# AdaLN block with stacked-part attention: other slots for all units, one DMA for the shift rows, another prologue, and a last batch that ends by token halves

## The diff under test

All slot tables have other numbers. The tables of the last two batches differ from the others; the very last batch ends by two halves of 256 tokens with functions of their own, some of its copies, the relu and the square on VectorE. `shift_turn` stands at slot 16 and not 18, the row maxima's chain on GpSimd ahead of it at 10 and not 12, and the shift rows go in one DMA and not three. Within a slot TensorE takes the first pass's tile ahead of the second pass's. In the prologue, x of batch 0 is loaded in two halves on two queues, the first ahead of all else; the six condition products are parted in two and four; the gate products leave the prologue and become four spare units in slots 26 to 29, with their copies one slot later; GpSimd issues three of the first K stack's DMAs and norms batch 1; and TensorE runs products of ones (`keep_busy`) that nothing reads. The stacks' DRAM buffer is doubled.

```diff
-MT_AT = 18
+MT_AT = 16
+SHIFT_AT = 14
 PV_AT = (36, 40, 44)
-COPY_AT = 45
+CHAIN_AT = 10
+MASK_AT = (31, 35, 36, 40)
+COPY_AT = 44
...
-    "V0": (10, 13), "V1": (34, 37), "OB0": (63,), "OB1": (89,), "WO": (93, 94, 97, 98),
-    "H2T": (110,), "KT": (117, 118), "R": (121, 122), "KV": (127, 129),
+    "V1": (30, 34), "OB0": (63,), "OB1": (90,), "WO": (93, 94, 94, 98), "H2T": (110,), "KT": (116, 117),
+    "R": (123, 127), "KV": (135, 137),
...
+LATE_PE = {
+    "OB1": (90,), "WO": (95, 96, 97, 97), "H2T": (104,), "KT": (107, 107), "R": (109, 110), "KV": (109, 110),
+}
...
+FIN_PE = {
+    "pv_a": -3, "pv_b": 0, "turn_0": 1, "ob_0": 3, "pv_c": 2, "wo_0": 3, "turn_1": 3, "wo_1": 4, "ob_1": 4,
+    "wo_2": 4, "wo_3": 4, "h2_0": 8, "keys_0": 8, "h2_1": 8, "r_0": 9, "keys_1": 10, "kv_0": 12, "r_1": 13,
+    "kv_1": 19,
+}
...
+GATE_AT = 26
+GATES = 4
+MAKE_GATES_AT = 18
...
             def load_shifts(gg):
                 b, pg = divmod(gg, STEPS)
                 sp.wait_ge(st_read, st_seq["MT", gg] + 1)
-                n = GH * TT
-                for i in range(PARTS):
-                    sp.dma_start(q_stack[STACK + i:STACK + i + 1, pg, :, :].rearrange("o h (q n) -> o (h q) n", n=P),
-                                 shift_T[i * n:(i + 1) * n, pg % 2, :]).then_inc(shift_loaded[pg], 16)
+                sp.dma_start(q_stack[STACK:SHIFTED, pg, :, :].rearrange("i h (q n) -> i (h q) n", n=P),
+                             shift_T[:, pg % 2, :]).then_inc(shift_loaded[pg], 16)
...
-            load_x(0)
+            sp.dma_start(x_in[:, 0:2, :], x[0].rearrange("(t p) c -> p t c", p=P)[:, 0:2, :]).then_inc(x_first[0], 16)
+            sp.dma_start(cond_wm[:, :], cond_mod).then_inc(s_cond, 16)
...
+            for hf in range(2):
+                sp.wait_ge(y_half, hf + 1)
+                sp.dma_start(out[B - 1].rearrange("(t p) c -> p t c", p=P)[:, tiles_of(hf), :],
+                             y[:, tiles_of(hf), :]).then_inc(stored, 16)
...
+            def mixed_keys(ps, lo, hi):
+
+                for now in (1, 0):
+                    last = nc.tensor.matmul(ps[:, lo:hi], lhsT=w_mixed[:, 1, now, :], rhs=h2T[:, lo + now:hi + now],
+                                            start=now == 1, stop=now == 0)
+                return last
...
+            def keep_busy(n):
+
+                for _ in range(n):
+                    nc.tensor.matmul(sq_bank[2][:, :], lhsT=ones_row[:, 0:P], rhs=ones_row[:, :], start=True, stop=True)
...
+            pe.wait_ge(s_ones_row, 1)
+            keep_busy(10)
             pe.wait_ge(s_silu, 1)
-            for i, j in enumerate((0, 1, 3, 4, 2, 5)):
-                last = nc.tensor.matmul(cond_bank[:, i * B:(i + 1) * B], lhsT=wm[:, j * C:(j + 1) * C],
-                                        rhs=silu_c[:, :], start=True, stop=True)
-            last.then_inc(s_setup_pe, 1)
+            condition(cond_bank, ((0, 0), (1, 1)), 2)
             pe.wait_ge(s_const, 1)
             spare_unit("HT", 0, 0)
+            condition(gate_bank, ((2, 3), (3, 4), (4, 2), (5, 5)), 0)
             for u in QK:
                 spare_unit(u, 0, 0)
                 spare_unit(u, 0, 1)
-            gate_units()
+            keep_busy(18)
             for S in range(END + 1):
+                if S < UNITS * B:
+                    p1_tile(S)
                 if 0 <= S - LAG < UNITS * B:
                     p2_tile(S - LAG)
...
+                if 0 <= S - GATE_AT < GATES:
+                    gate_unit(S - GATE_AT)
...
+            def half_h2T(hf):
+                act.wait_ge(h2_half, hf + 1)
...
+                nc.scalar.activation(h2T[:, 1 + hf * HALF:1 + (hf + 1) * HALF], turn_bank[:, cols_of(hf)], ACT.Identity,
+                                     bias=mod_T[:, 2, B - 1:B], scale=mod_T[:, 3, B - 1:B]).then_inc(h2T_half, 1)
...
             mid_part("Q0", 0)
             mid_part("K0", 0)
+            first_stack(act, 0, 1, (1, 2), s_first_k[0])
             hi_part("Q1", 0)
-            first_stack(act, 0, 1, s_first_k)
+            mid_part("Q1", 0)
             hi_part("K1", 0)
-            first_stack(act, 1, 1, s_first_k)
-            mid_part("Q1", 0)
+            first_stack(act, 1, 1, (1, 2), s_first_k[1])
             mid_part("K1", 0)
-            gate_reads()
...
             inverse_std(0, 0)
+            first_stack(pool, 0, 1, (0,), s_first_k_high)
             low_part("Q1", 0)
+            inverse_std(0, 1)
             low_part("K1", 0)
-            nc.gpsimd.memset(v_ones[:, :, :, HD:VW], 1.0).then_inc(s_ones, 1)
-            inverse_std(0, 1)
+            norm_second()
             for S in range(END + 1):
-                if group_due(SLOTS, S) is not None:
-                    shift_rows(group_due(SLOTS, S))
...
+                if group_due(CHAIN_AT, S) is not None:
+                    shift_rows(group_due(CHAIN_AT, S))
```

More of the change, by code:

```diff
@@ L86, in build, with plan, due, fin_due @@
     PROB = KB[TT]
[L88 to L96, removed]
+    def plan(table, late, last):
+        first = {u: at for u, at in table.items() if u not in late and (u not in ENDS)}
+        return [table] * (B - 2) + [{**first, **late}, {**first, **last}]
+    PE_PLAN = plan(PE_AT, LATE_PE, {})
+    ACT_PLAN = plan({u: at for u, at in ACT_AT.items()}, LATE_ACT, {})
+    ACT_PLAN[B - 1].pop("OB0")
+    DVE_PLAN = plan(DVE_AT, LATE_DVE, LAST_DVE)
+    POOL_PLAN = plan(POOL_AT, LATE_POOL, LAST_POOL)
+    SP_PLAN = plan(SP_AT, LATE_SP, LAST_SP)
+    def due(tables, S):
+        for b in range(B):
+            for u, at in tables[b].items():
+                for i, off in enumerate(at if isinstance(at, tuple) else (at,)):
+                    if S - off == UNITS * b:
+                        yield u, b, i
+    def fin_due(table, S):
+        return [(step[:-2], step[-1]) for step, at in table.items() if FIN + at == S]
+    def group_due(off, S, ends={}):
+        for back, at in ends.items():
+            if at is not None and S - at == SLOTS * (GROUPS - back):
+                return GROUPS - back
         gg, r = divmod(S - off, SLOTS)
-        return gg if r == 0 and 0 <= gg < GROUPS else None
+        return gg if r == 0 and 0 <= gg < GROUPS and GROUPS - gg not in ends else None
+    def pieces_of(ends, i):
+        return {back: at[i] for back, at in ends.items()}
     st_seq, sq_seq = {}, {}
@@ L109, in build @@
             sq_seq["p1", S] = len(sq_seq)
-        if group_due(OT_AT, S) is not None:
-            sq_seq["OT", group_due(OT_AT, S)] = len(sq_seq)
-    spare_seq = [(u, b) for S in range(END + 1) for u, b, i in due(PE_AT, S) if i == len(PE_AT[u]) - 1]
+        if group_due(OT_AT, S, OT_END) is not None:
+            sq_seq["OT", group_due(OT_AT, S, OT_END)] = len(sq_seq)
+    spare_seq = []
+    for S in range(END + 1):
+        spare_seq += [(u, b) for u, b, i in due(PE_PLAN, S) if i == len(PE_PLAN[b][u]) - 1]
+        if 0 <= S - GATE_AT < GATES:
+            spare_seq.append(("gate", S - GATE_AT))
     spare_no = {ub: i for i, ub in enumerate(spare_seq)}
@@ L210, in build @@
         stacked = [sem(f"stacked{g}") for g in range(STEPS)]
+        x_first = [sem(f"x_first{i}") for i in range(2)]
         x_loaded = sem("x_loaded")
         xres_loaded = sem("xres_loaded")
+        norm_first = sem("norm_first")
         norm_done = sem("norm_done")
@@ L254, in bank_of, with first_stack @@
             return START_BANK[u] if at_start(u, b) else spare[spare_no[u, b] % 2]
-        def first_stack(eng, g, i, seen):
+        def first_stack(eng, g, i, which_parts, seen):
             u, stack, which = (("Q0", q_stack, Q_PARTS), ("K0", k_stack, K_PARTS))[i]
-            for part, done in enumerate((hi_done[u], mid_done[u], lo_done[u])):
-                eng.wait_ge(done, 1)
+            for part in which_parts:
+                eng.wait_ge((hi_done[u], mid_done[u], lo_done[u])[part], 1)
                 for s in range(len(which)):
@@ L497, in spare_unit, with gate_unit @@
                     last.then_inc(ready[u], 1)
[L499 to L505, removed]
+            def gate_unit(n):
+                if n == 0:
+                    pe.wait_ge(s_gate_T, 1)
+                spare_bank_free("gate", n)
+                for i in range(4):
+                    last = nc.tensor.matmul(bank_of("gate", n)[:, i * C:(i + 1) * C], lhsT=gate_wide[:, 4 * n + i, :],
+                                            rhs=ident_f[:, :], start=True, stop=True)
+                last.then_inc(s_gate_units, 1)
@@ new lines, in half_turn, with half_ob @@
+            def half_turn(hf):
+                pe.wait_ge(out_half, hf + 1)
+                pe.wait_ge(sq_read, len(sq_seq))
+                for i in range(TT)[tiles_of(hf)]:
+                    last = nc.tensor.transpose(turn_bank[:, i * P:(i + 1) * P], out_t[:, i * P:(i + 1) * P],
+                                               ident_f[:, :])
+                last.then_inc(turned_half, 1)
+            def half_ob(hf):
+                pe.wait_ge(o_tok_half, hf + 1)
```

(161 more changed lines are left out.)

399 lines of the change are left out of this document (308 added, 91 removed), and 4 rows, old and new, of tables (ACT_AT, PE_AT).

## The program it belongs to

```python
mod = (_silu(L0_c) @ L0_wmod).reshape(L0_c.shape[0], 6, 1, -1)
sa, ca, ga, sb, cb, gb = (mod[:, 0], mod[:, 1], mod[:, 2], mod[:, 3], mod[:, 4], mod[:, 5])
ga = (2 * (ga >= 0) - 1) * jnp.maximum(jnp.abs(ga), 0.25)
gb = (2 * (gb >= 0) - 1) * jnp.maximum(jnp.abs(gb), 0.25)
h = _layernorm(x, axis=-1) * (1 + ca) + sa
x = x + ga * _L0_attn_ref(h, L0_attn_Wq, L0_attn_Wk, L0_attn_Wv, L0_attn_Wo)
h = _layernorm(x, axis=-1) * (1 + cb) + sb
x = x + gb * _L0_ffn_ref(h, L0_ffn_W_r, L0_ffn_W_k, L0_ffn_W_v, L0_ffn_mu_r, L0_ffn_mu_k)
```

## Baseline

| what | value |
|---|---|
| time before, median of 3 runs | 478.09 us (473.01 to 484.62) |
| the profiled execution's own time | 472.46 us |
| its span in the trace | 470.7 us |
| PE (TensorE matmul) busy | 392.4 us, 83% |
| DVE (VectorE) busy | 351.0 us, 75% |
| ACT (ScalarE) busy | 290.9 us, 62% |
| POOL (GpSimd) busy | 198.4 us, 42% |
| granted TensorE clock, mean | 0.952 |
| DMA | 57.23 MB, 122 GB/s |

### Its profile

The page is one execution under the profiler, slowest core; times in us unless marked ns, Lnnn a source line. Parts: engine busy times, 40 slices in busy tenths (PEclk is TensorE's granted clock), DMA queues, the critical chain, the costliest instruction groups (busy, mean ns, idle before and its releaser), DMA issues. The chain is left out here.

```text
span 470.7 us, 9338 instructions
## 1 busy us (share of the span) xinstructions
PE 392.4 (83%) x2924; PEld 226.2 (48%) x2924; DVE 351.0 (75%) x1362; ACT 290.9 (62%) x598; POOL 198.4 (42%) x393
## 2 busy tenths in 40 slices
PE   3476879998979879998799979998999898998844
PEld 2363433543545545554455545555555454554433
DVE  2469785884988787888788879888888788884132
ACT  1232665873758666876577756866687667777512
POOL 3032343452553643454454543465445534345220
PEclk9979797997999998999999999999999999999886
DMA  4593446433442543434533553344443551200000
GB/s 144 90 204 136 148 139 162 137 130 136 121 155 84 187 142 111 136 113 146 193 106 116 165 166 104 125 157 155 132 136 116 169 168 68 70 25 25 0 22 24
DMA packets 48796, 57.23 MB, mean 122 GB/s; under 512 B 5691, under 2 KB 42603, under 8 KB 48747
## 3 DMA queue, kind: packets, MB, share of 16 engines
q1 hardware_dynamic: 47643, 55.44, 36.9%
q10 hardware_dynamic: 1104, 1.18, 1.6%
HBM read 28.91 MB, written 25.69 MB: 116 GB/s over the span
## 5 line engine op out<-in xcount | busy, mean ns | idle before, releaser
L704 DVE CUSTOM_DVE_ANT_0 sq<-sq,causal 128x256 f32<-128x256 f32 (+3 forms) x512 | 243.6, 509 | 66.8 <-PE sq L398 58.6
L543 ACT ACTIVATE probs<-st 128x384 f32<-128x384 f32 (+1 forms) x384 | 197.9, 530 | 110.0 <-PE st L363 108.0
L363 PE MATMUL st<-q_stack,k_stack 99*128 99x128 bf16 (+3 forms) x512 | 137.9, 311 | 34.8 <-DMA q_stack<-shift_T 25.4
L398 PE MATMUL sq<-k_stack,q_stack 96*128 96x256 bf16 (+3 forms) x512 | 136.1, 307 | 6.4 <-DVE max_row L704 6.2
L879 POOL TENSOR_SCALAR_AFFINE_SELECT probs<-probs 128x512 f32<-128x512 f32 x128 | 79.8, 638 | 81.5 <-ACT probs L543 81.4
L363 PEld LDWEIGHTS st<-q_stack,k_stack 99*128 99x128 bf16 x512 | 47.0, 99 | 114.7 <-ACT probs L543 58.9
L423 PE MATMUL po<-probs,v_ones 128*32 128x512 f32 (+3 forms) x1024 | 91.4, 452 | 0.0
L704 DVE DVE_READ_ACCUMULATOR2_ANT max_row<- 128x1 f32 x512 | 71.6, 140 | 0.0
L398 PEld LDWEIGHTS sq<-k_stack,q_stack 96*128 96x128 bf16 x512 | 45.2, 99 | 23.6 <-issue 8.5
L891 POOL TENSOR_TENSOR parts<-rest,parts 128x512 bf16<-128x512 f32 x30 | 34.8, 1161 | 49.0 <-ACT parts L600 49.0
L423 PEld LDWEIGHTS po<-probs,v_ones 128*32 128x32 f32 x1024 | 23.5, 109 | 31.4 <-issue 24.6
(11 more groups left out here) (93 smaller groups left out, 421.9 us busy)
## 6 DMA issues: line engine op xcount, KB each, us to landing
stacks_dram<-parts SPq DMA_DIRECT2D x30, 384.0 KB, 2.8
q_stack<-stacks_dram SPq DMA_DIRECT2D x30, 384.0 KB
k_stack<-stacks_dram SPq DMA_DIRECT2D x30, 384.0 KB
stacks_dram<-parts SPq DMA_DIRECT2D x30, 256.0 KB, 3.1
stacks_dram<-parts SPq DMA_DIRECT2D x30, 128.0 KB, 3.0
x_in<-in_x_dram SPq DMA_DIRECT2D x8, 256.0 KB, 8.6
x_res<-in_x_dram SPq DMA_DIRECT2D x8, 256.0 KB, 4.5
out_dram<-y SPq DMA_DIRECT2D x8, 256.0 KB, 4.5
```

Of the source, the lines that this page charges most:

```text
L363: last = nc.tensor.matmul(st_bank[n % ST][:, at:at + N - kb * P], lhsT=k_stack[0:SHIFTED, pg, h, kb * P:(kb + 1) * P], rhs=q_stack[0:SHIFT ...
L398: last = nc.tensor.matmul(sq_bank[n % SQ][:, at:end], lhsT=q_stack[0:STACK, g, h, qb * P:(qb + 1) * P], rhs=k_stack[0:STACK, g, h, 0:(qb + ...
L543: nc.scalar.activation(probs[:, gg % 2, h, lo:hi], st_bank[n % ST][:, 0:hi - lo], ACT.Exp, scale=SCALE).then_inc(st_read, 1)
L704: last = nc.vector.tensor_tensor_reduce(out=row, in0=row, in1=causal[:, N - (qb + 1) * P:N], scale=1.0, scalar=LOWEST, op0=ALU.add, op1=AL ...
```

## A guess before measuring

The prediction took TensorE's in-order work to bound the prologue, TensorE the long middle, and one chain of mutually waiting engines the end. Its terms gave 478.1 - 5.5 - 14 - 8 = 450.6 us, forecast as 451, range 438 to 466.

## Timing with the edit

New time over old: 0.8889, so faster.

The changed kernel takes 421.56 us (median of 4 runs, 421.17 to 423.19); in the same comparison the kernel before takes 475.55 us (4 runs, 472.73 to 484.62). The ratio is 0.8889 with a 95% interval of 0.8812 to 0.8965: the change makes the kernel 11% faster.

What follows compares the result with a forecast made beforehand.

Steps and rivals of the forecast that it cites:

- The term for the middle: Long middle: of TensorE's 25.4 us wait ahead of the second pass, 14 us counted as gained, VectorE and score banks taking part back.
- The mechanism given: Middle, shift rows: one DMA in place of three, turned two slots earlier, should end nearly all of the 25.4 us wait.
- The prediction's way to the other side: New slots: units ahead of missing data block in-order engines about 0.8 us a group, near 480 us; 0.10 within 2%, 0.04 slower.
- The clock: Middle: the clock, 0.97 there, may gain a little; no time counted for it.
- A first tile at 23.5 us: Prologue: with the gates moved into slots, the first score tile waits for the stacks alone, 7 us less than 30.54 us.
- 1.5 us given back: After the prologue: moved gate products, their copies and the widening cost about 1.5 of the 7 us, leaving 5.5 us gained.
- A third of the last 23.7 us: End, from 447 us on: two halves overlap their steps in the chain of waiting engines, 8 us gained.

## Looking back

### Why the prediction was wrong

The direction was right and the size was not: 451 us were forecast, with 438 to 466 as the range, and 421.56 us were measured. A gain of 27.5 us was summed from three terms, 5.5 us in the prologue, 14 in the middle and 8 at the end; the spans differ by 51.3 us, and the three measured 5.5, 40.4 and 5.3.

**The main cause of the gain** is that TensorE, the limit of the long middle where both passes over the scores run, no longer stands still for the shift rows (the row maxima that a DMA puts into the query stack): 25.4 us of such waits are gone. Its idle time there fell from 41.4 to 10.3 us, and the middle from 376.1 to 335.7 us, 40.4 of the 51.3 us. It comes from the places of the turn, the loads and the stores in the tables, little from fewer DMAs and not from the order of tiles. Putting the shift rows' old slots and three DMAs back into the changed kernel cost 21.1 us (442.63 us), and lengthened the middle by 21.2 us; three DMAs at the early place cost 2.6 us (424.14 us), and the old order of the two tiles within a slot 0.6 us (422.19 us). From the other side, the early way of the rows put into the kernel before, with one number in the queue's table so that a batch's first stack goes out ahead of them, took the middle from 376.1 to 354.9 us and the time to 447.60 us.

**The term for the middle failed.** The prediction found the wait that ended with the shift rows, 25.4 us of TensorE's time, and then counted only 14 us of it, since VectorE at 82% and the round trips through the score banks would take a part back. So 11.4 us were written off. They were not lost: VectorE went to 89% of a shorter middle and TensorE to 97%. Waits for banks that VectorE reads for the row maxima rose by 3.2 us, to 6.7, and those for banks that ScalarE reads fell by 6.1, to 2.0. TensorE's idle time fell by 31.1 us, more than the whole 25.4, and its busy time by 9.3 us beside that, mostly the clock's doing, which the term had at nothing. The step from "the next engine is at 82%" to "a part is lost" had no row behind it: VectorE's 308 busy us in a stage of 376 us left 68 us of room.

**The mechanism given was also only half of it.** The prediction gave the gain to one DMA in place of three and a turn two slots earlier. One DMA alone in the kernel before left 21.6 of the 25.4 us of waiting and took 5.8 us off the middle. The rows were late for what stood ahead of their load on the sync engine's queue, in two ways. In the kernel before, the queue issued stores of Q and K parts between the copy of the rows and their load (18.4 us over the 32 groups, 0.8 us in the changed kernel); 8.8 of the 25.4 us of waiting fell on such groups. And the small load's packets ran only when those of the large transfer issued ahead of it were nearly through: 7.34 us from its issue to its tile behind 768 KB of stacks in one batch, 2.42 us behind 768 KB of stores in another; 15.1 of the 25.4 us fell on groups that were issued at once, but behind a stack. The Trainium skill, in its page "DMA: Bandwidth & Descriptors", section "Queues, rings and completion order", says that each DMA engine takes a ring's descriptors in ring order; the packets' times here agree with it. The changed kernel's rows stand behind the stack too, but early enough: their last packet starts 2.4 us ahead of their tile in one batch. That is not all of it: with the old slots of the rows put back, the changed kernel waited 3.3 us for the rows and 13.2 us for ScalarE to free the bank of the turn, and why the bank is free at slot 16 and not at 18 stays open.

**A rival of the same kind was real, at another price.** The prediction's way to the other side was that new slots put units ahead of data that is not there, about 0.8 us a group. With the turn, the chain and the load moved early in the kernel before and nothing else, this happened: the wait moved to each batch's first stack, 25.1 us in 7 waits, and the time was 474.12 us. The changed kernel avoids it since its tables put the stack ahead of the rows: the first stack goes out 10.34 us ahead of the tile that needs it, in one batch. That place alone, given to the stack in the kernel before beside the early rows, brought 474.12 down to 447.60 us. So the slots of the other units matter as much as the early turn. With the rows' old way in the new tables the middle is 356.9 us, against 376.1 in the kernel before; with the early way and the stack's place in the old tables it is 354.9; only both give 335.7. Of the 19.2 us that the old tables still cost there, 14.5 are idle time of TensorE, 9.4 of these in waits for rows behind a stack, and 4.8 are busy time. Which of the other changes, the doubled DRAM buffer among them, ends these was not tried.

**The clock was set aside.** The prediction said that it may gain a little. The middle spent 23.8 us at 1.2 GHz before and 4.9 us after, which is worth 9.5 us at twice the rate; TensorE's busy time fell by 9.3 us. Over the runs the time at 1.2 GHz was longest, 34.1 us, in the kernel with the longest waits (up to 4.1 us each) and shortest, 4.9 us, in the changed kernel, but it did not follow the waits one by one: in the kernel before, TensorE stood still for over 1.5 us eight times in the middle, and the clock fell at four of them, of 1.8 to 2.6 us, and not at the other four, of 1.6 to 2.9 us.

**The prologue came out right in sum by luck: two errors cancel.** A first tile at 23.5 us, 7 us earlier, was forecast, with 1.5 us given back. It started at 18.95 us, 11.5 earlier, and 6.0 us went back before the second pass began: the net is 5.5 us, as forecast. The first error was to leave the chain ahead of the stacks as it was. The projections start at 8.90 and not 11.61 us, and run at full clock; the records show 379 ns for a projection's product where 634 ns stood before. The second was to price the moved work alone. TensorE stood 3.40 us for batch 1's norm, which GpSimd now computes in 3.13 us, and the stretch behind the first tile ran at a mean clock of 0.80, where it had 1.00 before; TensorE's busy time in it rose by 2.5 us, from 10.3 to 12.8.

**The end was forecast a little high.** A third of the last 23.7 us, 8 us, was counted. From the second pass's last tile on, 8.9 us were gained, but the stretch ahead of it grew by 3.6 us, since work of the batch before the last was pulled into it (TensorE is busy 20.1 us there, 17.1 before). The net is 5.3 us. No run changes the prologue or the end by itself, and none leaves out the products of ones that nothing reads: these two accounts rest on the traces, and what those products do to the clock stays open.

### What to carry to other kernels

Where one engine limits a stage, count its whole wait as gain unless a row shows which other engine would take it back; here a neighbour at 82% took back 3.2 of 25.4 us. A queue that issues in order is an engine like any other: list what stands ahead of the load that is waited for, both as instructions still to be issued (a store whose data is not ready) and as bytes in flight, before putting the delay down to the load's own size or number. Moving one such load ahead of another may only move the wait, so change both and look for the wait's new name.

### What the runs showed of the hardware

A load of 12 KB took 2.42 us from issue to the tile that waited for it behind 768 KB of stores of 1 KB packets, and 7.34 us behind 768 KB of loads of 4 KB packets on the same queue; the stores' packets started within 2.3 us, the loads' within 6.4 us. In one batch a tile waited for a stack until 9.35 us after the stack's first issue. A middle with 41 us of TensorE's idle time had 23.8 us at 1.2 GHz, one with 10 us had 4.9 us. With the rows moved early and the stack behind them, the clock fell around the end of each of the seven waits for a stack, in which TensorE stood still for 3.2 to 4.1 us; in the kernel before it fell at four waits of 1.8 to 2.6 us and not at four others of up to 2.9 us.
